# Expert 0's last tiles: tile 8 by products too, routing of tiles 6 and 7 and weight splits moved, idle products added

## The chip, the cores and the metric

One core of one Trainium2 chip runs the whole kernel in one launch. The metric is the device time of one launch in microseconds, as the median of several runs; before, that is 269.25 us over three runs (267.77 to 270.69).

## What is computed

32 images give 16 patch tokens each by a product of patches with a matrix, 32 text tokens join them, so there are 32 sequences of 48 tokens with 192 features (1536 tokens). One attention layer and one mixture-of-experts layer follow, each on a layer norm and with a residual.

```python
h = concat([patches(x) @ W + b + pos_emb, txt], axis=1)
h = h + attn(layernorm(h))             # 12 heads of 16, rope over all features, causal
xf = layernorm(h).reshape(1536, 192)
top_p, top_i = top_k(softmax(xf @ gate_w.T), 2)
w = top_p / sum(top_p)
pos = cumsum(onehot(top_i)) - 1        # place in the expert, in token order
keep = pos < 480                       # capacity; a later token is dropped
z = rmsnorm(2 * buf) * norm_w[e]       # buf: the expert's 480 rows
y = buf + (silu(z @ w13_g) * (z @ w13_u)) @ w2
h = h + w[0] * y[first choice] + w[1] * y[second choice]
```

The place of a token in its expert depends on all tokens ahead of it, so routing runs in the order of the tiles.

## The kernel before

The 1536 tokens are 12 tiles of 128 (t = 0 to 11). The attention runs in 16 iterations j over pairs of sequence pairs, with two more to drain (`for j in range(NPAIR + 2)`, once in each engine's program). All is written out by hand: each engine has its own instruction stream in program order, and semaphores are the only other order.

An iteration j has on TensorE: values of pair j-2 (L508), v product (L462), scores (L483), the turn of the attention of pair j-2 (L517), the turn of the probabilities (L491), and for some j the query/key product of a later tile (L437), its turn (turn_qk, L445 and L451), the turn of a normed tile (turn_x, L429) and the output projection of a finished tile (project, L527). VectorE divides (L1038, L1042), adds the residual (L1056), takes the moments of the second norm (L1062 to L1064), chooses the two experts (L1069, L1071), shifts the scores (L1028, L1030) and makes norm1 for turn_x (L999) and the rotation (L1010 to L1019). ScalarE copies out of PSUM and takes exponentials. GpSimd puts the rotated parts together and takes powers (L1320).

Tables at the head of the file say which tile or batch a step serves in iteration j. For routing there are batches of tiles: `BATCHES = [(0, 1, 2), (3, 4, 5), (6, 7, 8), (9,), (10, 11)]`. A batch goes through route (VectorE, one-hot of the choices, L1097 to L1102), gap (L1108, L1110; it waits for the power of the batch's last tile from GpSimd), positions (TensorE, prefix sums, L542 to L545), assign (VectorE, slot numbers, L1117 to L1126), weight (ScalarE, L849) and weights (GpSimd, L1342 to L1351). Then scatter(t) on GpSimd writes the 128 normed rows of a tile to their two slots in DRAM with two indirect DMAs (L1360). SyncE gathers an expert's 480 rows with one DMA (L390).

For expert 0 the last tiles do not go through DRAM. `LATE = 9`: once the rows of tiles 0 to 8 are written, expert 0's rows are gathered, scaled on ScalarE (L924) and brought into PSUM banks 4 and 5 by products with the identity (early_rows, L760 and L763). Tiles 9, 10 and 11 are added there by products of their normed rows (late_z) with a matrix that holds a one where token and slot meet (late_hot, last_hot; made on VectorE by a comparison with a row of slot numbers, L1137). For tile 9 that is one full f32 product in three pieces (late_product, L749), for tiles 10 and 11 the rows are split into a high and a low part (late_high on ScalarE, late_rest on GpSimd for tile 10 and on VectorE for tile 11) that use a faster product (last_product, L753). Their rows are scattered as well, for the other experts; expert 0's rows are read again for the final sum. All of it lies between the last pairs and expert 0 (about 115 to 136 us).

Then the experts run, each: prepare (ScalarE, L908 and L910, high part of z), z_rest (VectorE, L1234 and L1238), up (L661 to L669), silu and product, down (L697). The weights w13 of an expert are split into a high and a rest part: split_high on ScalarE (L866) and split_rest on VectorE (L1143, L1145, semaphore `s_wl`). Those of experts 0 and 1 are split in the pairs; split_rest(0, 0), (0, 1), (1, 0) and (1, 1) stand in iterations 12, 13, 14 and 15. expert(e) starts on TensorE when both parts are there:

```python
            def expert(e):
                pe.wait_ge(s_wl, 2 * (e + 1))
                pe.wait_ge(s_zh, 2 * e + 1)
```

turn(1), the transposes of expert 1's scaled rows (L648), stands near the end of expert 0. Expert 1's gather waits for all scatters (`s_late`).

## Time and profile before

| what | value |
|---|---|
| median of three runs | 269.25 us (267.77, 269.25, 270.69) |
| the profiled execution's own time | 267.94 us |
| its span, first to last instruction | 266.1 us |
| mean granted TensorE clock | 0.963 |

The profile is of one execution. Its span is 1.8 us shorter than its time, which also holds what lies around the instructions. PE is TensorE's matmuls, PEld its weight loads, DVE is VectorE, ACT ScalarE, POOL GpSimd, SP SyncE, which issues DMAs. Lxxx is the line of the kernel before. In a timeline a bracket at the end of a row says how long the engine stood idle ahead of it and what ended that.

### The profile page before, as it was taken

What the parts mean: (1) busy time and instruction counts of PE and PEld (TensorE: products, weight loads), DVE (VectorE), ACT (ScalarE), POOL (GpSimd) and SP (SyncE); (2) the same over time, 40 slices, a digit from 0 to 9 for tenths busy, and PEclk for the clock granted to TensorE, in tenths of its full rate; (3) what the DMA queues carried; (4) which work ended last, traced back from release to release, by engine and by line L of the source; (5) the groups of instructions that cost most, each with busy time, mean ns of one, the idle gap of its engine ahead of it and who ended that gap; (6) DMA issues with size and microseconds to landing.
All of it is one profiled execution on the core that took longest, in us unless ns stands there. A gap on an engine that the chain in (4) does not pass through costs nothing.

```text
span 266.1 us, 6003 instructions
## 1 busy us (share of the span) xinstructions
PE 234.9 (88%) x2243; PEld 199.9 (75%) x2244; DVE 166.6 (63%) x481; ACT 112.6 (42%) x249; POOL 133.6 (50%) x170
## 2 busy tenths in 40 slices
PE   6889999999999998755799999999999999999920
PEld 2767868777776876643478989898998989899920
DVE  6555769797877779957733585655748385654310
ACT  0122655556564677620342372544527071634100
POOL 0342424565657588577871073817355371808550
PEclk9999999999999999995799999999999999999975
DMA  6961499992013012112965994925546180513321
GB/s 228 302 230 24 116 208 220 227 193 70 16 49 122 2 34 66 48 51 59 286 177 123 209 221 58 246 28 175 97 134 141 51 217 13 97 14 35 36 30 14
DMA packets 27180, 31.05 MB, mean 117 GB/s; under 512 B 3212, under 2 KB 23504, under 8 KB 27151
## 3 DMA queue, kind: packets, MB, share of 16 engines
q1 hardware_dynamic: 19871, 24.61, 35.2%
q0 software_dynamic: 5760, 5.38, 12.2%
q10 hardware_dynamic: 1520, 0.67, 1.1%
q8 instruction: 18, 0.29, 0.5%
q14 instruction: 11, 0.09, 0.1%
HBM read 20.34 MB, written 10.08 MB: 114 GB/s over the span
## 4 chain that ended last, share of the span: by engine, by line
PE 70%; DVE 9%; DMA 6%; issue 5%; POOL 4%; ACT 3%; SPq 0%; POOLq 0%; DVEq 0%; ACTq 0%
PE bank L697 15%; PE scores L661 5%; PE scores L668 5%; PE scores L662 5%; PE scores L669 5%; PE scores L665 5%; PE bank L508 4%; PE bank L462 3%; PE bank L437 2%; PE bank L438 2%; PE bank L648 2%; PE scores L483 2%; DMA early<-in_tokw 2%; PE scores L491 2%; PE scores L445 2%
## 5 line engine op out<-in xcount | busy, mean ns | idle before, releaser
L1408 POOL DMA_INDIRECT out_rows<-blank,tok x32 | 55.7, 1741 | 62.2 <-DVE blank L1248 52.5
L937 ACT ACTIVATE blank<-scores 128x480 f32<-128x480 f32 (+1 forms) x36 | 18.9, 526 | 61.5 <-PE scores L669 61.5
L697 PE MATMUL bank<-w_sb,blank 128*120 128x192 f32 x256 | 43.3, 326 | 0.3 <-DVE blank L1259 0.3
L697 PEld LDWEIGHTS bank<-w_sb,blank 128*120 128x120 f32 x256 | 41.3, 183 | 0.6 <-issue 0.5
L1259 DVE TENSOR_TENSOR blank<-blank,scores 128x480 f32<-128x480 f32 (+1 forms) x36 | 21.6, 599 | 29.4 <-ACT blank L937 29.4
L1360 POOL DMA_INDIRECT slots<-rows,slot x24 | 25.0, 1041 | 9.9 <-issue 6.5
L661 PE MATMUL scores<-z0h,wah 128*128 128x480 f32 (+1 forms) x72 | 27.0, 376 | 0.0
L668 PE MATMUL scores<-z,wbh 128*128 128x480 f32 (+1 forms) x72 | 25.7, 357 | 0.0
L662 PE MATMUL scores<-z0h,wal 128*128 128x480 f32 (+1 forms) x72 | 25.6, 357 | 0.0
L669 PE MATMUL scores<-z,wbl 128*128 128x480 f32 (+1 forms) x72 | 25.6, 356 | 0.0
L665 PE MATMUL scores<-z0l,wah 128*128 128x480 f32 (+1 forms) x72 | 24.3, 355 | 0.0
L1248 DVE SCALAR_TENSOR_TENSOR blank<-bank,keys,blank 120x192 f32<-120x192 f32 x32 | 11.9, 413 | 19.6 <-PE bank L697 19.3
L1302 POOL TENSOR_TENSOR kk<-rc,rs 128x128 f32<-128x128 f32 x12 | 5.5, 458 | 25.2 <-DVE rs L1019 25.1
L822 ACT COPY vbd<-bank 48x192 f32<-48x192 f32 x32 | 10.2, 320 | 14.3 <-PE bank L462 13.8
L829 ACT ACTIVATE pr<-sm 128x576 f32<-128x576 f32 x16 | 11.0, 685 | 11.2 <-DVE sm L1030 11.2
L508 PEld LDWEIGHTS bank<-vbd,pT 128*64 128x64 f32 (+1 forms) x384 | 12.4, 130 | 3.8 <-issue 2.5
L462 PE MATMUL bank<-wv_sb,xT 65*48 65x96 f32 (+1 forms) x256 | 15.1, 249 | 0.0
L668 PEld LDWEIGHTS scores<-z,wbh 128*128 128x128 f32 x72 | 13.6, 188 | 2.1 <-DVE z L1238 0.4
L837 ACT COPY pT<-scores 128x336 f32<-128x336 f32 x32 | 12.5, 441 | 6.0 <-PE scores L491 5.9
L661 PEld LDWEIGHTS scores<-z0h,wah 128*128 128x128 f32 x72 | 13.6, 189 | 1.7 <-issue 0.4
L508 PE MATMUL bank<-vbd,pT 128*64 128x34 f32 (+1 forms) x384 | 14.2, 220 | 0.7 <-ACT pT L837 0.6
L665 PEld LDWEIGHTS scores<-z0l,wah 128*128 128x128 f32 x72 | 13.5, 188 | 1.7
(178 smaller groups left out, 508.1 us busy)
## 6 DMA issues: line engine op xcount, KB each, us to landing
early<-in_w SPq DMA_DIRECT2D x8, 512.0 KB, 4.9
early<-in_w SPq DMA_DIRECT2D x16, 256.0 KB, 6.5
keys<-slots SPq DMA_DIRECT2D x9, 378.8 KB, 7.9
w_sb<-in_w SPq DMA_DIRECT2D x8, 384.0 KB, 4.4
slots<-blank SPq DMA_DIRECT2D x1, 3030.0 KB, 18.5
early<-in_patches SPq DMA_DIRECT2D x4, 384.0 KB, 7.8
h_all<-in_hinit SPq DMA_DIRECT2D x1, 864.0 KB, 6.7
early<-in_tokw SPq DMA_DIRECT2D x1, 576.0 KB, 5.4
```

The source lines that it names most:

```text
L462: mm = pe.matmul(v_o[odd * HALF:odd * HALF + S, two * D // 2:(two + 1) * D // 2], xT[0:(P, D1 + 1)[n], n, g, lo + two * S:lo + (two + 1) * S],
L508: mm = pe.matmul(val_o[some, p * w:(p + 1) * w], pT[:, j % 2, p, some], vbd[:, j % 2, two, p, :, :].rearrange("p a b -> p (a b)"), start=T ...
L661: pe.matmul(o, wah[:, par, cols], z0h[:, par, some], start=True, stop=False)
L662: pe.matmul(o, wal[:, par, cols], z0h[:, par, some], start=False, stop=False)
L665: pe.matmul(o, wah[:, par, cols], z0l[:, par, some], start=False, stop=False)
L668: pe.matmul(o, wbh[:, par, cols], z1[:, par, some], start=False, stop=False)
L669: return pe.matmul(o, wbl[:, par, cols], z1[:, par, some], start=False, stop=True)
L697: mm = pe.matmul(o, hT[:, m, c * CR:(c + 1) * CR], w2_sb[:, par, m, :], start=(m == 0), stop=(m == MH - 1))
L937: act.activation(sg[:, i % 2, some], up_bank[2 * (i % 2)][:, some], ACT.Silu).then_inc(s_silu, 1)
L1259: dve.tensor_tensor(hT[:, i % MH, some], sg[:, i % 2, some], up_bank[2 * (i % 2) + 1][:, some], ALU.mult).then_inc(s_hT, 1)
L1360: pool.indirect_dma_start(out=slots, out_offset=bass.IndirectOffsetOnAxis(ap=slot[:, 2 * t + k:2 * t + k + 1], axis=0), in_=rows[:, t, :], ...
L1408: pool.indirect_dma_start(out=out, out_offset=bass.IndirectOffsetOnAxis(ap=tok[:, e, c:c + 1], axis=0), in_=yw[e % 2][:, c, :], in_offset= ...
```

## The change

What it does:

- Expert 0 reaches tile 8 by a product too: `LATE` is 8, the first gather waits for tiles 0 to 7, and there are two late tiles (8, 9) in front of the last two (10, 11). Batches are now (6, 7), (8, 9), (10, 11); small buffers get a place number `AT`.
- Tiles 6 and 7 are routed in iteration 13 and assigned in 14, in another PSUM bank. Their scatters stand in iterations 14 and 15; tile 8's stands in 16 on GpSimd, behind a wait for the first gather, as its slots are written for the other experts alone.
- The places of tiles 8 and 9 are made on ScalarE as relu(1 - |place - slot|), two passes each; those of 10 and 11 stay on VectorE. late_first(8) goes to GpSimd in iteration 15, late_first(10) from GpSimd to VectorE.
- split_rest(0, 1) moves behind the last norm2, split_rest(1, 0) and (1, 1) into expert 0. SyncE loads w13 of expert 3 behind the gathers instead of ahead of them.
- VectorE does norm1 and the rotation ahead of norm2, statistics and route. TensorE projects ahead of turn_qk in iterations 8 and 12.
- Idle products (a zero operand, 512 columns, their result overwritten): three in iteration 16, four and three in iteration 17; the two between the late products go.

```diff
-ROUTED = {6: 0, 10: 1, 14: 2, 16: 3}
+ROUTED = {6: 0, 10: 1, 13: 2, 16: 3}
-SCATTERED = {7: (0,), 8: (1,), 9: (2,), 11: (3,), 12: (4,), 13: (5,), 15: (6, 7), 16: (8,)}
-LATE = 9
+SCATTERED = {7: 0, 8: 1, 9: 2, 11: 3, 12: 4, 13: 5, 14: 6, 15: 7}
+LATE, LAST = 8, 10
-BATCHES = [(0, 1, 2), (3, 4, 5), (6, 7, 8), (9,), (10, 11)]
+BATCHES = [(0, 1, 2), (3, 4, 5), (6, 7), (8, 9), (10, 11)]
+AT = [0, 0, 0, 2, 0]
...
@@ sync
             sp.wait_ge(s_disp, 32 * LATE)
             gather(0)
             residual(9, NT)
-            for e in range(2, 4):
-                sp.wait_ge(s_wl, 2 * (e - 1))
-                load_w13(e)
+            sp.wait_ge(s_wl, 2)
+            load_w13(2)
...
             for e in range(2, E):
-                if e >= 4:
+                if e >= 3:
                     sp.wait_ge(s_wl, 2 * (e - 1))
                     load_w13(e)
...
@@ tensor
                 if j in ASSIGNED:
-                    positions(ASSIGNED[j], pos_o)
+                    positions(ASSIGNED[j], pos_o if ASSIGNED[j] < 2 else qk_o)
+                if j == NPAIR + 1:
+                    pe.wait_ge(s_sh, NPAIR)
+                if j >= NPAIR:
+                    pe.wait_ge(s_posr, 3)
+                    stay_warm(3 if j == NPAIR else 4, b4[:, :])
                 if j >= 2 and j not in MULTIPLIED:
                     attention(j)
+                if j == NPAIR + 1:
+                    stay_warm(3, b4[:, :])
...
+                if j in PROJECTED and j in TURNED and j not in MULTIPLIED:
+                    project(PROJECTED[j])
                 if j in TURNED:
...
-            pe.wait_ge(s_latez, 1)
-            pe.wait_ge(s_onehot, 1)
+            pe.wait_ge(s_latez, 2)
             pe.wait_ge(s_v, 2 * NPAIR)
-            late_product(0)
-            stay_warm(2)
+            pe.wait_ge(s_latehot, 1)
+            for n in range(2):
+                late_product(0, n)
             positions(4, late_pos)
-            late_product(1)
+            pe.wait_ge(s_latehot, 2)
+            for n in range(2):
+                late_product(1, n)
             pe.wait_ge(s_zn, 1)
...
@@ scalar
+            def late_places():
+                act.wait_ge(s_first, 1)
+                act.wait_ge(s_places, 16)
+                for i in range(2):
+                    act.activation(late_hot[:, i, :], places_sb, ACT.Abs, bias=first[:, AT[3] + i:AT[3] + i + 1],
+                                   scale=-1.0).then_inc(s_far, 1)
+                    act.wait_ge(s_far, i + 1)
+                    act.activation(late_hot[:, i, :], late_hot[:, i, :], ACT.Relu, bias=small_sb[:, ONE0:ONE0 + 1],
+                                   scale=-1.0).then_inc(s_latehot, 1)
...
+            late_places()
             for n in range(3):
                 act.wait_ge(s_nw[n], 16)
             act.wait_ge(s_zs[0], 16)
             for c in range(CC):
                 ins = act.mul(zn[:, c, 0:D], zs[:, 0, c, 0:D], zs[:, 0, c, RMS_COL:RMS_COL + 1])
-                if c == 1:
-                    late_high(10)
             ins.then_inc(s_zn, 1)
+            late_high(10)
             late_high(11)
...
@@ vector
-                if 12 <= j < 16:
-                    split_rest(*divmod(j - 12, 2))
+                if j == 12:
+                    split_rest(0, 0)
                 if j == NPAIR:
                     norm2(9)
                     assign(3, late_pos)
-            late_places(3)
+                    late_slots(3)
             residual(11)
             moments(11)
             choose(11)
             route(4)
+            late_first(10)
             late_first(11)
             gap(4)
             assign(4, late_pos)
-            late_places(4)
+            late_slots(4)
+            last_places()
             late_rest(11)
             norm2(10)
             norm2(11)
+            split_rest(0, 1)
...
-                    if more and e >= 1 and 1 <= i <= 2:
+                    if more and 1 <= i <= 2:
                         split_rest(e + 1, i - 1)
...
@@ gpsimd
-                if j in ROUTED and j < NPAIR:
+                if j in SCATTERED and j != 13:
+                    scatter(SCATTERED[j])
+                if j in ROUTED:
                     weights(ROUTED[j])
-                for t in SCATTERED.get(j, ()):
-                    scatter(t)
+                if j == 13:
+                    scatter(SCATTERED[j])
+                if j == NPAIR - 1:
+                    late_first(8)
                 if j == NPAIR:
                     late_first(9)
-                    weights(3)
-            late_first(10)
+                    pool.wait_ge(s_zs[0], 16)
+                    scatter(8)
             power2(11)
             late_rest(10)
-            pool.wait_ge(s_zs[0], 16)
             scatter(9)
             weights(4)
```

late_slots(b) is the first half of the old late_places (the smaller of a token's two slots), last_places its second half (the comparison) for tiles 10 and 11.

What stands on GpSimd from scatter(5) on, iterations 13 to 15, before (`slots<-rows,slot` is a scatter, `dev<-vp` a power, `total` to `rows<-wk` the weights):

```order
L1360 DMA slots<-rows,slot 3840x202 [waits rms_in_row,row_ready,weights_ready,slot_ready]
L1360 DMA slots<-rows,slot 3840x202
L1320 TENSOR_TENSOR dev<-vp,small_sb 128x3 [waits variance2_ready]
L1323 TENSOR_TENSOR rows<-dev 128x1 [waits rstd2_rms_ready]
L1342 TENSOR_SCALAR total<-ratio 128x3 [waits ratio_ready,hots_ready]
L1344 TENSOR_TENSOR wts<-total,small_sb 128x3 [waits share_step]
L1346 TENSOR_TENSOR wts<-wts,ratio 128x3 [waits share_step]
L1348 TENSOR_TENSOR wk<-hot,wts 128x48 [waits share_step]
L1351 TENSOR_TENSOR rows<-wk 128x3x8 [waits share_step]
L1360 DMA slots<-rows,slot 3840x202 [waits rms_in_row,row_ready,weights_ready,slot_ready]
L1360 DMA slots<-rows,slot 3840x202
```

and now:

```order
L1366 TENSOR_SCALAR total<-ratio 128x2 [waits ratio_ready,hots_ready]
L1368 TENSOR_TENSOR wts<-total,small_sb 128x2 [waits share_step]
L1370 TENSOR_TENSOR wts<-wts,ratio 128x2 [waits share_step]
L1372 TENSOR_TENSOR wk<-hot,wts 128x32 [waits share_step]
L1375 TENSOR_TENSOR rows<-wk 128x2x8 [waits share_step]
L1384 DMA slots<-rows,slot 3840x202 [waits rms_in_row,row_ready,weights_ready,slot_ready]
L1384 DMA slots<-rows,slot 3840x202
L1345 TENSOR_TENSOR dev<-vp,small_sb 128x3 [waits variance2_ready]
L1348 TENSOR_TENSOR rows<-dev 128x1 [waits rstd2_rms_ready]
L1384 DMA slots<-rows,slot 3840x202 [waits rms_in_row,row_ready,weights_ready,slot_ready]
L1384 DMA slots<-rows,slot 3840x202
```

The weights of tiles 6 and 7 have moved ahead of the scatter of tile 5, and the scatters of tiles 6 and 7 have the power of tile 8 ahead of them but no weights.

What stands on TensorE from the last turn of attention (`bank<-ident_sb,att`) to the early rows (`bank<-ident_sb,blank`), before (`bank<-blank,rs` is a late product, `idle_sb` an idle product, `hots` the positions of batch 4):

```order
L517 MATMUL bank<-ident_sb,att 128x112 [waits attention_ready,oT_ready,logits_ready,output_gate_copied]
L517 MATMUL bank<-ident_sb,att 128x112
L527 MATMUL bank<-wo_sb,oT 128x200 [waits logits_ready,oT_ready]
L528 MATMUL bank<-wo_sb,oT 128x200
L749 MATMUL bank<-blank,rs 128x480 [waits v_ready,late_places_ready,late_z_ready]
L416 MATMUL scores<-idle_sb 128x512 x2
L543 MATMUL scores<-hots,before_sb 128x8 [waits scores_shifted,positions_read,hots_ready]
L542 MATMUL scores<-hots,every_sb 128x8
L543 MATMUL scores<-hots,before_sb 128x8
L545 MATMUL scores<-hots,every_sb 128x8 x2
L749 MATMUL bank<-blank,rs 64x480 x2
L760 MATMUL bank<-ident_sb,blank 128x120 [waits z_scaled]
```

and now:

```order
L518 MATMUL bank<-ident_sb,att 128x112 [waits attention_ready,oT_ready,logits_ready,output_gate_copied]
L518 MATMUL bank<-ident_sb,att 128x112
L417 MATMUL bank<-idle_sb 128x512 x3
L528 MATMUL bank<-wo_sb,oT 128x200 [waits logits_ready,oT_ready]
L529 MATMUL bank<-wo_sb,oT 128x200
L759 MATMUL bank<-blank,rs 128x480 [waits late_places_ready,v_ready,late_z_ready]
L759 MATMUL bank<-blank,rs 64x480 x2
L544 MATMUL scores<-hots,before_sb 128x8 [waits scores_shifted,positions_read,hots_ready]
L543 MATMUL scores<-hots,every_sb 128x8
L544 MATMUL scores<-hots,before_sb 128x8
L546 MATMUL scores<-hots,every_sb 128x8 x2
L759 MATMUL bank<-blank,rs 128x480 [waits late_places_ready]
```

Three idle products have come between turn and projection, tile 8's whole product stands ahead of the positions, and tile 9's follows behind them with a wait of its own; the early rows come behind that.

What stands on VectorE in iteration 10 behind the shift of the scores, before (`rows` is norm2, `chosen` to `gapd` route and gap of batch 1, `xn` norm1, `gx`, `rc`, `rs` the rotation):

```order
L1075 TENSOR_SCALAR rows<-h_all,mv,dev 128x192 [waits rstd2_rms_ready]
L1097 CAST chosen<-choice 128x6 [waits choice_ready,weights_ready,slot_ready]
L1099 TENSOR_TENSOR hot<-small_sb,chosen 128x48 [waits vector_step_C]
L1102 TENSOR_TENSOR hots<-hot 128x24 [waits vector_step_C]
L1108 TENSOR_TENSOR gapd<-top 128x3
L1110 TENSOR_TENSOR gapd<-gapd,dev 128x3 [waits rstd2_rms_ready,vector_step_C]
L999 TENSOR_SCALAR xn<-h_all,mv,dev 128x192 [waits rstd1_ready,xn_turned]
L1010 TENSOR_SCALAR gx<-bank,dev 128x8 [waits q_ready,k_ready,qk_product]
L1013 TENSOR_TENSOR rc<-bank,rope_sb 128x384
L1019 TENSOR_TENSOR rs<-bank,rope_sb 128x192 x2
```

and now:

```order
L1018 TENSOR_SCALAR xn<-h_all,mv,dev 128x192 [waits rstd1_ready,xn_turned]
L1094 TENSOR_SCALAR rows<-h_all,mv,dev 128x192 [waits rstd2_rms_ready]
L1029 TENSOR_SCALAR gx<-bank,dev 128x8 [waits q_ready,k_ready,qk_product]
L1032 TENSOR_TENSOR rc<-bank,rope_sb 128x384
L1038 TENSOR_TENSOR rs<-bank,rope_sb 128x192 x2
L1116 CAST chosen<-choice 128x6 [waits choice_ready,weights_ready,slot_ready]
L1118 TENSOR_TENSOR hot<-small_sb,chosen 128x48 [waits vector_step_C]
L1121 TENSOR_TENSOR hots<-hot 128x24 [waits vector_step_C]
L1127 TENSOR_TENSOR gapd<-top 128x3
L1129 TENSOR_TENSOR gapd<-gapd,dev 128x3 [waits rstd2_rms_ready,vector_step_C]
```

norm1 is first now, and the rotation stands ahead of route and gap.

## Rows read from the trace of the kernel before

**Rows 1.** Chain of waits, 117 to 151 us: start us, us, what (five steps)

```profile
122.36 2.40 DMA slots<-rows,slot
124.77 3.72 DMA keys<-slots
...
130.53 2.06 PE bank L760 x8
...
134.16 1.94 PE bank L753 x8
...
149.21 0.82 PE bank L648 x8
```

**Rows 2.** Timeline of GpSimd: start us, us, instruction [idle before <-releaser]

```profile
109.07 0.83 POOL L1342 TENSOR_SCALAR total<-ratio 128x3 f32<-128x3 f32 x1 [1.16 <-ACT ratio L849]
...
113.71 1.62 POOL L1360 DMA_INDIRECT slots<-rows,slot  x1 [1.92 <-DVE rows L1075]
...
119.17 0.90 POOL L1320 TENSOR_TENSOR dev<-vp,small_sb 128x3 f32<-128x3 f32 x1
...
123.36 1.08 POOL L1326 TENSOR_SCALAR rs<-h_all,mv,dev 128x192 f32<-128x192 f32 x1
...
133.38 0.28 POOL L1342 TENSOR_SCALAR total<-ratio 128x2 f32<-128x2 f32 x1
...
136.20 1.08 POOL L1360 DMA_INDIRECT slots<-rows,slot  x1 [0.85 <-POOL rows L1351]
...
140.15 0.97 POOL L1360 DMA_INDIRECT slots<-rows,slot  x1 [0.30 <-issue]
```

**Rows 3.** Timeline of VectorE, 107 to 148 us, same columns

```profile
107.78 0.15 DVE L1097 CAST chosen<-choice 128x6 f32<-128x6 uint32 x1
...
108.58 1.22 DVE L1143 TENSOR_TENSOR wal<-early,wah 128x1024 fp32r<-128x1024 f32 x1
...
120.17 0.17 DVE L1110 TENSOR_TENSOR gapd<-gapd,dev 128x1 f32<-128x1 f32 x1 [2.99 <-POOL dev L1320]
...
125.39 0.36 DVE L1056 TENSOR_TENSOR h_all<-bank,h_all 128x192 f32<-128x192 f32 x1 [1.14 <-PE bank L528]
...
132.42 0.29 DVE L1087 TENSOR_TENSOR z0l<-rc,z0l 128x128 fp32r<-128x128 f32 x1
...
135.97 0.72 DVE L1234 SCALAR_TENSOR_TENSOR z0l<-bank,nw_sb,z0h 128x480 fp32r<-128x480 f32 x1 [2.52 <-ACT z0h L908]
...
146.60 0.95 DVE L1154 TENSOR_TENSOR blank<-keys 120x768 f32<-120x768 f32 x1
```

**Rows 4.** Windows of TensorE: granted clock (PEclk) in two single microseconds

```profile
core 0: us, PE busy (x), PEclk, DMA share, GB/s
121.00:122.00 1.00, 0.00 (x0) 0.50 0.00 0
128.00:129.00 1.00, 1.00 (x8) 1.00 1.07 367
```

**Rows 5.** Timeline of TensorE, five places between 61 and 129 us

```profile
61.70 0.41 PE L429 MATMUL bank<-ident_sb,xn 128*128 128x128 f32 x2 [0.67 <-issue]
...
96.58 0.66 PE L445 MATMUL scores<-ident_sb,kk 128*128 128x128 f32 x4 [0.64 <-ACT pT L837]
...
122.64 0.61 PE L517 MATMUL bank<-ident_sb,att 112*128 112x112 f32 x2 [4.32 <-DVE lg L1057]
...
125.15 1.80 PE L749 MATMUL bank<-blank,rs 128*128 128x480 f32 x2
...
128.03 1.03 PE L749 MATMUL bank<-blank,rs 128*64 128x480 f32 x4
```

**Rows 6.** Timeline of ScalarE: a pass over 480 columns in expert 0

```profile
138.80 0.57 ACT L937 ACTIVATE blank<-scores 128x480 f32<-128x480 f32 x1 [0.69 <-PE scores L669]
```

**Rows 7.** Landing times: row scatters (line 1360), then gathers (tile keys)

```profile
DMA to landing us min/median/max: 2.4/2.5/6.2
...
DMA to landing us min/median/max: 3.7/7.9/12.0
```

125 lines of the change are left out of this document (62 added, 63 removed).

## The prediction

> **What bounds the kernel now.** I read the chain of waits between 117 and 151 us first, then the timelines of GpSimd, VectorE and TensorE over the same stretch, and last the windows for the clock. Times without another word are on the clock of the profiled execution of before.
>
> From about 136 us TensorE works through eight experts almost without a gap, so the experts' end moves with their start. What can be won lies ahead of them, and the chain of waits shows where [rows 1]: a run of row scatters on GpSimd whose last one for tile 8 starts at 122.36 and lands in 2.40, the gather of expert 0's rows (3.72 more), the scaling on ScalarE, TensorE's products with these rows from 130.53, the products of the last tiles at 134.16, and the experts. GpSimd sets the date of that run. It stands idle 1.16 us for the weights of batch 2 and 1.92 us for tile 6, then issues five pairs of scatters, and the power that tile 9 needs comes only at 119.17, behind four of them [rows 2]. VectorE stands 2.99 us for this power [rows 3], and TensorE 4.32 us behind VectorE [rows 5]; in that stretch its granted clock falls to 0.50, the level of 1.2 GHz [rows 4].
>
> **Part 1, the attention pairs up to iteration 12.** The change puts norm1 and the rotation on VectorE ahead of norm2, of route and of the statistics. TensorE waits for xn 0.67 us at 61.70 [rows 5]; two more such waits, of about the same length, come in iterations 9 and 10. Batch 0 or 1 is routed just ahead of norm1 in two of the three. Route and gap take 108.58 - 107.78 = 0.80 us [rows 3], more than the wait, so two waits go, about 0.65 each; in iteration 9 only the norm2 ahead (some 0.3) moves away. In iterations 8 and 12 TensorE waits 0.64 us for pT ahead of turn_qk [rows 5]; the projection, whose operand is there and which takes about as long, now stands in that wait. The sum is 1.3 + 0.3 + 1.3 = 2.9 us if all of it passes to the end. VectorE has little slack in these iterations, so I take 2.2 and keep 0 and 2.9 as the ends.
>
> **Part 2, GpSimd from iteration 13 to the power of tile 9.** Tiles 6 and 7 are routed one iteration earlier, tile 8 leaves batch 2, and three of VectorE's weight splits (1.22 each) leave iterations 13 to 15. What goes from GpSimd: its idle 1.16 and 1.92 [rows 2], since the weights of tiles 6 and 7 are asked for directly behind power 7 and both scatters find their slots ready. Two of its instructions ran long while a split ran on VectorE: the first scatter took 1.62 and the share sum 0.83, against 0.97 for a later scatter and 0.28 for the share sum of another batch [rows 2]; 1.2 us go with that. What is added ahead of power 9 is late_first(8), priced by the same instruction for tile 9 at 1.08 [rows 2]. So power 9 starts at 119.17 - 3.08 - 1.2 + 1.1 = 116.0; I put 116.2, for a short wait for the ratio. VectorE reaches this wait some 2 us ahead of it, as its work for the pairs has got shorter by three splits, 3.6 us. So the wait of 2.99 shrinks to about 2 and ends 3.0 us earlier.
> The rule that bears on this: the Trainium skill, page "GPSIMD Engine Reference", section "Specifications", has GpSimd's way to memory shared with VectorE and contended by VectorE instructions with two SBUF inputs. A split is one of these, and the two long instructions agree. By that rule the new place of the split of expert 0's second half, beside the last scatters, lengthens GpSimd's tail; part 5 prices it from the rows of GpSimd alone.
>
> **Part 3, from there to the last tile's residual.** VectorE now has two tiles in batch 3, and the minimum of their slots (late_slots) stands ahead of divide(15): 0.4 more. So TensorE's last turn of attention comes 2.6 earlier. Idle products are put into the pairs: three and four where TensorE would wait anyway, at no cost, and three between that turn and the last projection. There they run beside ScalarE's copy of oT, and what sticks out is about 0.1 us at full clock and 0.7 at half. If the clock holds, everything there runs at full rate and some 0.8 us more are won; then residual 11 (125.39 before [rows 3]) comes at 122.1, else at 123.5. Between the two warm groups TensorE still waits about 3 us for VectorE, against 4.32 before [rows 5], so I expect the clock to fall again and to come back sooner, because the late products follow at once.
>
> **Part 4, tail to expert 0.** Gather 0 no longer waits for tile 8. The last scatter that it needs starts at about 114.2, lands at 116.6, and the rows are in at 120.4 (3.7 as in [rows 1]). The four scalings end at about 125, since ScalarE first makes the two places of tiles 8 and 9. That is four operations on 480 columns; ScalarE takes 0.57 for one that reads scores from PSUM [rows 6], so some 2.4 us, from 121.1 to 123.5. The Trainium skill, page "ScalarE: Activation LUTs", section "Rules for kernel authors", says to use VectorE and not ScalarE for relu and its like. By that rule one comparison on VectorE would do instead of two passes here; the row on VectorE decides what that is worth: the chain ends on VectorE, so the passes on idle ScalarE cost nothing unless TensorE runs out of other work.
> TensorE has the late products twice: 0.8 to 1.8 for the full one and 1.03 for its two halves [rows 5], so 1.9 at full and 3.5 at half clock are added, and two idle products go. From 122.3 it does both tiles' products, positions 4 and the early rows, and is done at 128.0 to 130.4. VectorE needs from residual 11 to the end of late_rest 7.3 before (125.39 to 132.71 [rows 3]), 1.4 of it waiting for power 11. That wait becomes about 0.7, as power 11 stands behind scatter 8 on GpSimd, but a second late_first (0.3) is added: about 6.5. So late_rest ends at 128.9 to 129.7, and the last products that started at 134.16 can start then. Behind it stand two norm2 (0.55) and the split of the second half (1.22), which before had been done in iteration 13; it ends at 130.7 to 131.5, and z_rest(0) starts behind it, against 135.97 before [rows 3]. The gain up to expert 0 is 5.3 with the clock kept, 4.4 without.
>
> **Part 5, expert 1.** Its rows come with the gather behind the last scatter, which started at 140.15 [rows 2]. In the new order GpSimd has at 117.1: weights 3 (2.6 with its wait), late_first(9) 1.1, scatter 8 (2.9), powers 10 and 11 (2.3), late_rest(10) 1.2, scatter 9 (2.4), weights 4 to the next scatter (136.20 - 133.38 = 2.8 [rows 2]) and three scatters (3.9). The sum is 19.2, so the last one starts at 136.3, or 136.9 if the split beside it costs 0.6: 3.3 to 3.9 earlier than before. Expert 1's scaling found its rows in at 146.60 [rows 3] and had 1.1 us to spare before turn(1) at 149.21 [rows 1]. So from turn(1) on no more than 4.4 to 5.0 can be kept. The splits of expert 1 in expert 0 (two of 1.22) fit between the products of hT, which each take far less of VectorE than TensorE needs for a step.
> The tail gives 4.3, and with part 1 the sum is 6.5: the profiled execution would take 267.94 - 6.5 = 261.4. The median of the three runs shown lies 1.3 above that execution (269.25), so by the median it is 262.75, and I take 262.5. A measurement of this kernel can tell about 1% from no change.
>
> **The rivals.**
> - (a) The pairs do not shrink: VectorE and ScalarE fill the gaps that TensorE loses, and only the tail's 4.3 stay. For it speaks that VectorE is busy for most of these iterations, so that it may be the next to bind; against it that TensorE's wait is the one that ended last there. 269.25 - 4.3 = 265.0.
> - (b) Gather 1 becomes the bound. A scatter's data land in 2.4 at best and 6.2 at worst [rows 7], and w13 of expert 2 is now loaded at the time of the last scatters. With 3.8 us more, the tail gives 0.6, and 269.25 - 2.2 - 0.6 = 266.4. Against it: before, w13 of two experts was in flight there.
> - (c) The clock stays at half through the whole tail, for the late products are longer. All of TensorE's work from 122.3 is then some 10.2 us (twice 3.3 for the late products, 3.6 for the early rows, whose first half took 2.06 at that clock [rows 1]), the last products start at 132.5, and the tail gives 1.6: 265.5. Against it: before, the clock came back at once when the late products ran, 1.00 at 128 to 129 [rows 4].
> - (d) Slower: scatter 8 waits on GpSimd for gather 0, and power 10 and 11, on which VectorE's last routing hangs, are queued behind it. A gather lands in 3.7 at best and 12.0 at worst [rows 7]. At 12.0 the rows come at 128.7, power 11 at 133, z_rest(0) at 138.2 instead of 135.97, expert 1 equally late: +2.2, and without part 1 it ends at 271.4. It decides from a landing of about 10 us on. Against it: gather 0 starts while little else moves, and it took 3.72.
>
> **How the numbers follow.** Forecast 0.62, (a) 0.13, (b) 0.09, (c) 0.12, (d) 0.04. The lower end takes 2.9 and 5.3 from the median and some more for a run at the low end of the three: 259.8. The upper end holds (a) and (c) and just (b): 266.5. All but (d) and a part of (b) and (a) lie more than 1% (2.7 us) below 269.25: faster 0.87, within 1% 0.09, slower 0.04.
>
> **What would show it.** Right: TensorE's waits for xn in iterations 6 and 10 and for pT in 8 and 12 are gone; VectorE's wait for the power of tile 9 ends 5 us earlier; the gather of expert 0 lands before late_slots' places are made; the last products wait for VectorE and no longer for the early rows; splits no longer lie beside the scatters of tiles 6 and 7; turn(1) about 6.5 earlier than 149.21. Wrong: a wait of TensorE at turn(1) of over 1 us, an idle time of GpSimd ahead of scatter 8 of more than 1 us, or a clock of 0.50 past 130 us.

## The result, and the profile after

The changed kernel takes 265.62 us (median of 20 runs, 263.94 to 268.3), the kernel before 268.86 us in runs on the same chip (20, from 267.19, with one at 594.46). The ratio is 0.9891 with a 95% interval of 0.9862 to 0.9919, so about 2.9 us are gained, where 6.5 had been forecast; the ratio goes by the fast runs alone, which is why it gives 2.9 and the two medians 3.2. The profiled execution of the changed kernel takes 265.72 us, with a span of 263.9 against 266.1 before and a mean granted clock of 0.976 against 0.963.

One caution first. Executions differ already ahead of iteration 0, and all later dates shift with that. The scores of iteration 0 are shifted on VectorE at 24.41 us in the profile of before, at 24.76 in that of after, and at 24.4 to 26.6 in the profiles of the experiments that dates are read from. Times below are as the profiles show them; where two profiles are compared to a few tenths, the time is counted "from iteration 0", with this date taken off (before 24.41, after 24.76).

The chain of waits of after, from the last attention to expert 1 (start us, us, what):

```profile
120.47 0.38 PE bank L518 x2
...
124.14 0.91 POOL dev L1345
125.31 0.90 POOL dev L1345
...
130.47 1.85 POOL wts L1368
...
138.01 3.25 DMA slots<-rows,slot
141.28 3.98 DMA keys<-slots
145.46 0.86 DVE blank L1176
...
146.71 1.04 PE bank L658 x8
```

Against [rows 1] the scatter and the gather in the chain are no longer those of tile 8 and expert 0 but the last scatter (138.01) and the gather of expert 1 (141.28). The chain goes from GpSimd through them straight into turn(1), with expert 0's products beside it and not in it. So in this execution the end is set by GpSimd's chain, and TensorE waits. Another execution of the same kernel (experiment 9) has TensorE's own chain ending last.

The timeline of GpSimd, after (start us, us, instruction [idle before <-releaser]):

```profile
97.22 1.91 POOL L1345 TENSOR_TENSOR dev<-vp,small_sb 128x3 f32<-128x3 f32 x1
...
104.00 0.23 POOL L1366 TENSOR_SCALAR total<-ratio 128x2 f32<-128x2 f32 x1 [0.41 <-ACT ratio L861]
...
106.59 1.11 POOL L1384 DMA_INDIRECT slots<-rows,slot  x1 [0.65 <-POOL rows L1375]
...
110.84 1.04 POOL L1384 DMA_INDIRECT slots<-rows,slot  x1 [0.67 <-DVE rows L1094]
...
115.75 1.04 POOL L1351 TENSOR_SCALAR rs<-h_all,mv,dev 128x192 f32<-128x192 f32 x1
116.76 0.90 POOL L1345 TENSOR_TENSOR dev<-vp,small_sb 128x3 f32<-128x3 f32 x1
...
121.73 1.11 POOL L1384 DMA_INDIRECT slots<-rows,slot  x1 [0.46 <-issue]
...
130.47 1.84 POOL L1368 TENSOR_TENSOR wts<-total,small_sb 128x2 f32<-128x2 f32 x1
...
138.01 1.84 POOL L1384 DMA_INDIRECT slots<-rows,slot  x1 [0.30 <-issue]
```

The idle 1.16 and 1.92 of [rows 2] are gone, but three short ones stay (0.41, 0.65, 0.67). The power for tile 9 starts at 116.76 (119.17 before). The first line and the last two belong together. The power for tile 6 takes 1.91 beside a weight split on VectorE at 97.16, where that for tile 9 takes 0.90. And at the end the power for the weights of batch 4 takes 1.84 where the same operation took 0.71 at 118.66, and the last scatter 1.84 where the three of its row group ahead took 0.97 to 1.10. Both start within 0.3 us of a split, as the timeline of VectorE, after, shows:

```profile
117.75 0.18 DVE L1129 TENSOR_TENSOR gapd<-gapd,dev 128x2 f32<-128x2 f32 x1 [2.83 <-POOL dev L1345]
...
122.90 0.36 DVE L1075 TENSOR_TENSOR h_all<-bank,h_all 128x192 f32<-128x192 f32 x1 [1.39 <-PE bank L529]
...
130.50 1.22 DVE L1167 TENSOR_TENSOR wbl<-early,wbh 128x1024 fp32r<-128x1024 f32 x1
131.64 0.72 DVE L1259 SCALAR_TENSOR_TENSOR z0l<-bank,nw_sb,z0h 128x480 fp32r<-128x480 f32 x1
...
137.79 1.22 DVE L1165 TENSOR_TENSOR wal<-early,wah 128x1024 fp32r<-128x1024 f32 x1
...
145.28 0.17 DVE L1174 CAST tok<-keys 120x4 uint32<-120x4 f32 x1 [3.05 <-DMA keys<-slots]
```

VectorE's wait for the power ends at 117.75 (120.17 in [rows 3]), the last residual comes at 122.90 (125.39), z_rest(0) at 131.64 (135.97). Then VectorE idles 3.05 us for the gather of expert 1; in [rows 3] the same place shows no wait. The timeline of TensorE, after:

```profile
62.40 0.87 PE L463 MATMUL bank<-wv_sb,xT 128*48 128x96 f32 x16 [0.37 <-ACT xT L816]
...
64.49 0.61 PE L484 MATMUL scores<-keys,qT 64*48 64x96 f32 x17 [0.81 <-issue]
...
120.47 0.38 PE L518 MATMUL bank<-ident_sb,att 112*128 112x112 f32 x2 [3.49 <-DVE lg L1076]
...
122.67 3.00 PE L759 MATMUL bank<-blank,rs 128*128 128x480 f32 x6
...
129.73 0.48 PE L763 MATMUL bank<-last_hot,z0h 128*128 128x480 f32 x1
...
146.71 1.04 PE L658 MATMUL bank<-ident_sb,blank 120*128 120x120 f32 x8 [1.86 <-DVE blank L1177]
```

The wait for xn of [rows 5] at the end of iteration 6 is gone, but right behind it, in iteration 7, TensorE now waits 0.37 us for the copy of xT, and then it stops for 0.81 in the middle of the scores, between two products of the same operands; the profile names no engine and no transfer as the cause. Expert 0's first product starts at 131.78 (136.09 before), 4.3 earlier; turn(1), after a wait of 1.86, only 2.3 to 2.5 earlier (149.05 to 149.21 before, without a wait). Some 2.0 us that had been won are given back inside expert 0. The windows of TensorE's clock, after (us, then share and count of PE, PEld, DVE, ACT and POOL, PEclk, DMA share, GB/s):

```profile
121.00:122.00 1.00, 1.00 (x6) 0.75 (x5) 0.48 (x4) 0.97 (x3) 0.54 (x2) 0.69 0.00 0
124.00:125.00 1.00, 1.00 (x3) 0.30 (x4) 0.80 (x6) 1.00 (x4) 0.98 (x2) 0.60 0.74 238
125.00:126.00 1.00, 1.00 (x10) 0.40 (x7) 0.47 (x3) 0.68 (x3) 0.92 (x3) 1.00 0.49 148
```

The clock falls to 0.50 only between 121 and 125 and stays at 1.00 from there; [rows 4] had 0.50 at 121 already.

### The profile page after: what moved, and what is told of

It reads as the page before. It is cut to its first block, busy times and chain, and to the rows that moved or that the text cites. A ratio compares the mean times of both kernels' runs of the same rounds, so it can differ in the third digit from the quotient of the medians.

```text
span 263.9 us, 6034 instructions
## 1 busy us (share of the span) xinstructions
PE 237.7 (90%) x2257; PEld 199.7 (76%) x2257; DVE 167.9 (64%) x481; ACT 115.0 (44%) x253; POOL 134.9 (51%) x170
## 4 chain that ended last, share of the span: by engine, by line
PE 56%; DVE 14%; POOL 10%; issue 7%; DMA 6%; ACT 3%; SPq 0%; POOLq 0%; DVEq 0%
PE bank L707 14%; PE scores L671 4%; PE scores L679 4%; PE scores L678 4%; PE scores L672 4%; PE scores L675 4%; POOL slots L1384 4%; PE bank L658 2%; PE bank L509 2%; DMA early<-in_tokw 2%; POOL dev L1345 2%; DVE mx L1047 2%; PE bank L463 2%; DVE sm L1049 2%; PE bank L438 2%
## 5 line engine op out<-in xcount | busy, mean ns | idle before, releaser
L1435 POOL DMA_INDIRECT out_rows<-blank,tok x32 | 56.4, 1761 | 60.6 <-DVE blank L1273 44.5
L1384 POOL DMA_INDIRECT slots<-rows,slot x24 | 25.6, 1068 | 8.9 <-issue 6.8
L679 PEld LDWEIGHTS scores<-z,wbl 128*128 128x128 f32 x72 | 13.6, 189 | 1.6
```

The costliest lines, as they stand in the source:

```text
L679: return pe.matmul(o, wbl[:, par, cols], z1[:, par, some], start=False, stop=True)
L1384: pool.indirect_dma_start(out=slots, out_offset=bass.IndirectOffsetOnAxis(ap=slot[:, 2 * t + k:2 * t + k + 1], axis=0), in_=rows[:, t, :], ...
L1435: pool.indirect_dma_start(out=out, out_offset=bass.IndirectOffsetOnAxis(ap=tok[:, e, c:c + 1], axis=0), in_=yw[e % 2][:, c, :], in_offset= ...
```

## The experiments

Ratios are to the kernel before in the same session, with 95% intervals. For the changed kernel the number to compare with is 0.9891 [0.9862, 0.9919]. Experiments 1 to 8 ran on one chip, 9 to 12 on another, each with the kernel before beside them.

**1. Part 1 alone, in the kernel before.** VectorE's order of steps and project ahead of turn_qk as in the changed kernel, nothing else:

```diff
@@ vector: the old order of the steps out, the changed kernel's in
+                if j in X_TURNED:
+                    norm1(X_TURNED[j][-1])
                 if j - 2 in PROJECTED and j <= NPAIR:
                     norm2(PROJECTED[j - 2])
+                if j in MULTIPLIED:
+                    rotate(MULTIPLIED[j])
...
@@ tensor
+                if j in PROJECTED and j in TURNED and j not in MULTIPLIED:
+                    project(PROJECTED[j])
```

> The kernel before with part 1 of the change alone (norm1 and rotation first on VectorE, projection ahead of turn_qk in iterations 8 and 12). Theory V (VectorE itself binds these iterations, TensorE's waits are only its echo): within 0.6 us of before, ratio 0.998 to 1.001, and the scores of iteration 13 are shifted at the same time as before within 0.5 us. Theory P (the prediction's: TensorE's waits ended last): 2.2 us faster, ratio 0.992.

Measured: 267.29 against 268.85 us, 0.9945 [0.9905, 0.9984], so 1.5 us (0.4 to 2.6). Iteration 13 comes 1.5 earlier from iteration 0 on, and so does the power of tile 9. There is no stop in the scores of iteration 7. But VectorE already waits for expert 1's rows ahead of turn(1), and TensorE 0.48 us behind it, so the gather is the bound even there (timeline of VectorE):

```profile
145.96 0.17 DVE L1154 CAST tok<-keys 120x4 uint32<-120x4 f32 x1 [1.66 <-DMA keys<-slots]
```

**2. The changed kernel without part 1** (the same edit taken back).

> The changed kernel with the old order of the pairs on VectorE and TensorE. Theory V: within 0.6 us of the changed kernel, ratio to before 0.987 to 0.992. Theory P: 2.2 us slower than the changed kernel, ratio to before 0.997.

Measured: 266.54, 0.9921 [0.9887, 0.9956]. It stands 0.8 us above the changed kernel, less than the intervals can tell apart. From iteration 0 the power of tile 9 comes 92.6 us on, against 94.8 before and 92.0 in the changed kernel: the new tail brings 2.1 at that place, part 1 brings 0.6 more on top, though alone it brought 1.5. TensorE's waits for xn are back (0.66 at the end of iteration 6), the stop in iteration 7 is gone, though TensorE's instructions are the same up to there. TensorE does not wait at turn(1) in this profile: its clock is at 0.50 from 123 to 129, and from the power of tile 9 to expert 0's first product it takes 16.7 us, hardly less than before (16.9).

**3. Expert 1's splits one step later.** They stand behind steps 2 and 3 of expert 0, behind GpSimd's last scatter:

```diff
+                    if more and (2 <= i <= 3 if e == 0 else 1 <= i <= 2):
+                        split_rest(e + 1, i - (2 if e == 0 else 1))
                     if more and i == (0 if e else MH - 1):
                         scale(e + 1)
-                    if more and 1 <= i <= 2:
-                        split_rest(e + 1, i - 1)
```

> The changed kernel with the splits of expert 1's weights one step later in expert 0 (behind steps 2 and 3 in place of 1 and 2), so that none lies beside the last scatter. Theory C (a split on VectorE with two operands in memory slows GpSimd beside it, and gather 1 binds at turn(1)): the last scatter takes 1.0 in place of 1.84, gather 1 lands 0.9 earlier, TensorE's wait of 1.86 at turn(1) shrinks to about 1.0, and the kernel gains 0.9 us (ratio to before 0.986). Rival D (the landing is late because of w13 of expert 2 in the same queues): the scatter is faster, the landing and the wait stay within 0.3.

Measured: 265.57, 0.9887 [0.9836, 0.9938]. The last scatter is short again. Timeline of GpSimd, then of VectorE:

```profile
138.00 0.98 POOL L1384 DMA_INDIRECT slots<-rows,slot  x1 [0.30 <-issue]
...
144.52 0.17 DVE L1174 CAST tok<-keys 120x4 uint32<-120x4 f32 x1 [0.43 <-DMA keys<-slots]
```

So the split beside the scatter is what lengthened it: its data are in 2.39 us after its start (3.25 in the changed kernel), and the gather is issued 0.87 earlier (140.41 for 141.28). VectorE finds the rows at 144.52 instead of 145.28. That its wait shrinks from 3.05 to 0.43 is for the most part not the gather's doing, as the two splits now fill the time in which it waited. The split of expert 0's second half still costs GpSimd something: it starts with the share sum here (130.19), which takes 1.28 where it took 0.30, and the power behind it is short (0.72). In the time it shows nothing that can be told: this execution's expert 0 started 0.7 later (132.45), with the clock low for longer, and with turn(1) at 145.94 behind a wait of 0.37 both bounds lie close together.

**4. No idle products in the last pairs** (the ten of iterations 16 and 17 out).

```diff
-                    stay_warm(3 if j == NPAIR else 4, b4[:, :])
...
-                if j == NPAIR + 1:
-                    stay_warm(3, b4[:, :])
```

> The changed kernel without its ten idle products. Theory: they pay for themselves only through the clock. If they hold or bring back the clock, without them the clock is at 0.50 for longer in 116 to 126 us and expert 0 starts 0.5 to 1.5 later, but turn(1) waits for gather 1 in any case, so the kernel is 0 to 0.6 us slower. Rival: they do nothing for the clock and the three ahead of the projection stick out by 0.1 to 0.7, so without them expert 0 starts that much earlier.

Measured: 265.48, 0.9886 [0.9838, 0.9935]. The clock is at 0.50 from 119 on to 125, longer than with them in the profile above, and the last residual comes at 123.51 instead of 122.90, but the kernel is not slower. That fall is not the idle products' alone to decide: in the profile of experiment 3, which has them, the clock was at 0.50 from 119 to 125 too. The last scatter, apart from the split here, takes 0.97, and turn(1) still waits 0.52 for its rows.

**5. Tile 8's two scatters left out.** The rows of tile 8 then are missing in the experts other than 0, and expert 1's gather waits for two scatters fewer.

```diff
-            sp.wait_ge(s_late, 32 * (NT - LATE))
+            sp.wait_ge(s_late, 32 * (NT - LATE - 1))
...
                     late_first(9)
                     pool.wait_ge(s_zs[0], 16)
-                    scatter(8)
```

> The changed kernel without the scatter of tile 8's rows (its two writes are left out, so the experts other than 0 miss them; the wait for gather 0 stays). Theory G (GpSimd's queue sets gather 1, and gather 1 sets turn(1)): GpSimd has 2.4 to 2.9 us less ahead of the last scatter, VectorE's wait of 0.75 for the power of tile 11 goes too, TensorE no longer waits at turn(1), and turn(1) comes 1.9 to 2.6 us earlier than in the changed kernel: ratio to before 0.980 to 0.984. Rival: the gather is late for another reason (DMA queues), then at most 0.7 us are gained, ratio 0.987.

Measured: 264.99 against 269.13, 0.9839 [0.9795, 0.9882]; 1.4 us below the changed kernel by the ratios, with overlapping intervals. GpSimd has about 2.4 us less to issue, and yet the last scatter, counted from iteration 0, is at 113.1 where it was at 113.25. The timeline of GpSimd shows where the work went:

```profile
122.75 0.88 POOL L1345 TENSOR_TENSOR dev<-vp,small_sb 128x3 f32<-128x3 f32 x1
...
126.47 0.85 POOL L1345 TENSOR_TENSOR dev<-vp,small_sb 128x3 f32<-128x3 f32 x1 [2.56 <-DVE vp L1083]
```

It turned into a wait of 2.56 for the moments of tile 11, whose residual came late: TensorE's clock was at 0.50 from 121 to 127 in this execution. GpSimd's queue and the last residual are two bounds of nearly the same date. Turn(1) comes at 121.0 from iteration 0, 0.9 earlier than in the changed kernel and not the 1.9 to 2.6 that were expected, though the ratio is as expected; the gain in date is that of a last scatter which takes 0.98, apart from the split.

**6. Power of tile 10 ahead of scatter 8** (scatter 8 moves behind the power in iteration 17).

```diff
                 if j - 1 in PROJECTED:
                     power2(PROJECTED[j - 1])
+                if j == NPAIR + 1:
+                    pool.wait_ge(s_zs[0], 16)
+                    scatter(8)
...
-                    pool.wait_ge(s_zs[0], 16)
-                    scatter(8)
```

> The changed kernel with the power of tile 10 ahead of scatter 8 on GpSimd. Theory G: VectorE's wait for the power of tile 11 (0.75) goes and expert 0 starts 0.5 earlier, but the scatters come no earlier, so the wait at turn(1) grows by as much and the time stays within 0.3 us of the changed kernel. Rival (expert 0's start still counts in full): 0.6 us faster.

Measured: 265.83, 0.9894 [0.9847, 0.9941]. The clock stays at 1.00 through the tail and the last residual comes at 121.98, but the power of tile 11 still lies behind scatter 8, and VectorE's wait for it is 1.54 where it was 0.75. So expert 0 starts no earlier (107.2 from iteration 0 on, 107.0 in the changed kernel), which was not expected. Turn(1) stands at 146.74 behind a wait of 2.00, with the last scatter at 137.94 and 1.81 long.

**7. late_first(8) on VectorE instead of GpSimd** (in iteration 15).

```diff
@@ vector
+                if j == NPAIR - 1:
+                    dve.tensor_scalar(late_z[0], h_all[:, 8, :], mv2[:, 0, 0:1], dev2[:, 8, 1:2],
+                                      ALU.subtract, ALU.mult).then_inc(s_latez, 1)
@@ gpsimd
-                if j == NPAIR - 1:
-                    late_first(8)
```

> The changed kernel with the first-stage rows of tile 8 (late_first(8)) made on VectorE in iteration 15, where it stands idle 1.12 us, in place of GpSimd. Theory G: the power of tile 9 comes 1.0 earlier (115.7), VectorE's wait of 2.83 becomes 1.8, and expert 0, the last scatter and turn(1) all come 1.0 earlier: 1.0 us faster, ratio to before 0.985 to 0.986. Rival V (VectorE's own work sets the date): 0.3 or less.

Measured: 266.03, 0.9888 [0.9841, 0.9935]. The expected gain of about 1 us did not come. The power of tile 9 is earlier (115.32) and so is the last residual (120.83), but GpSimd's timeline then reads:

```profile
121.83 1.11 POOL L1387 DMA_INDIRECT slots<-rows,slot  x1 [1.97 <-DMA keys<-slots]
...
125.36 0.91 POOL L1348 TENSOR_TENSOR dev<-vp,small_sb 128x3 f32<-128x3 f32 x1
```

Scatter 8 waits 1.97 for gather 0, which is issued when it was (117.27), and powers 10 and 11 queue behind it as late as before (124.24 and 125.36, for 124.14 and 125.27 in the changed kernel). This is the mechanism of rival (d), at a small size.

**8. Edits 3, 6 and 7 together.**

> The changed kernel with all three: late_first(8) on VectorE, the power of tile 10 ahead of scatter 8, the splits of expert 1 behind steps 2 and 3. Theory G: expert 0 starts 1.5 earlier and gather 1 lands 1.0 to 1.9 earlier, so 1.0 to 1.9 us faster than the changed kernel, ratio to before 0.982 to 0.986, with a wait of 1 to 2 us left at turn(1).

Measured: 263.72 against 269.13, 0.9796 [0.9758, 0.9834]: 5.5 us below the kernel before, and the interval lies below that of the changed kernel. Timeline of GpSimd, then of TensorE:

```profile
122.10 0.86 POOL L1348 TENSOR_TENSOR dev<-vp,small_sb 128x3 f32<-128x3 f32 x1
...
124.07 1.10 POOL L1387 DMA_INDIRECT slots<-rows,slot  x1 [0.83 <-DMA keys<-slots]
...
139.18 0.97 POOL L1387 DMA_INDIRECT slots<-rows,slot  x1 [0.30 <-issue]
...
147.14 1.04 PE L658 MATMUL bank<-ident_sb,blank 120*128 120x120 f32 x8 [1.18 <-DVE blank L1177]
```

Power 10 now lies ahead of the wait for the gather, and the last scatter is short. From iteration 0 it starts at 112.6 (113.25 in the changed kernel), and turn(1) at 120.55 (121.95; 124.64 before). This profiled execution took 266.17, the most of its six runs, as its iteration 0 came 1.8 later than in the changed kernel's; so only dates from there on are compared. They show 1.4 of the 2.6 us by which the ratios differ, which is within the intervals.

**9. The changed kernel once more**, for the spread of its profile.

> The changed kernel once more, to stand beside the others of this set: ratio to before 0.986 to 0.992, a stop of TensorE of 0.7 to 0.8 us in the middle of the scores of iteration 7 that no semaphore explains, and a wait of 1 to 2 us at turn(1).

Measured: 267.28 (12 runs) against 269.59, 0.9903 [0.9861, 0.9944]. The stop of iteration 7 is at the same product but 0.16 us long, power 9 comes 3.2 earlier than before from iteration 0 on (2.8 in the first profile), and the last scatter, apart from the split this time, takes 0.97. The clock is at 0.50 from 123 to 129, expert 0 starts at 108.3 from iteration 0 (107.0 in the first profile), and turn(1) has no wait, where one of 1 to 2 us had been expected. Its chain of waits goes through ScalarE's two passes for a late place and TensorE's late products:

```profile
121.55 0.71 ACT blank L867
122.28 0.70 ACT blank L870
123.12 3.74 PE bank L759 x6
127.08 2.98 PE bank L759 x6
```

The late products take 3.74 and 2.98 us here, with the clock at 0.50 for nearly all of them; in the first profile it is 3.00 and 2.01. Turn(1) still comes at 121.3 from iteration 0, earlier than in the first profile (121.95). So either chain can end last in this kernel, GpSimd's by 1.86 us in one profile and TensorE's in the other.

**10. The stop: the same idle work at the start in twice as many products.** Twelve more products, 24 instructions with their weight loads, stand ahead of all the rest:

```diff
-            stay_warm(12)
+            for _ in range(24):
+                pe.matmul(sc[0][:, 0, 0:256], idle_sb[:, 0:P], idle_sb[:, 0:256], start=True, stop=True)
```

> The changed kernel with the twelve idle products at the start cut into twenty-four of 256 columns: the same columns, but 24 TensorE instructions more (12 products and their weight loads) ahead of everything. Theory F (the stop in iteration 7 is TensorE waiting for its next block of code, so it is tied to a place in the program): the stop moves to about 24 instructions earlier in the stream, near the end of the v product of iteration 7, and is of the same order (0.5 to 1.0). Rival (a data wait of the scores): it stays behind the seventh product of the scores. The time is within 0.5 us of the changed kernel in both cases.

Measured: 267.72, 0.9933 [0.9888, 0.9978], which is 0.8 us above experiment 9 by the ratios, within the intervals. Timeline of TensorE:

```profile
46.81 0.26 PE L492 MATMUL scores<-ident_sb,pr 112*128 112x112 f32 x1 [1.23 <-issue]
...
65.28 0.24 PE L463 MATMUL bank<-wv_sb,xT 65*48 65x96 f32 x1 [0.65 <-issue]
65.59 0.67 PE L484 MATMUL scores<-keys,qT 64*48 64x96 f32 x24
```

The 24 scores run without a stop. It stands ahead of the last v product, and from there to the old place (one v product, four of the mask, seven of the scores) are 12 products: just as many as were added. A second stop of 1.23 has come at 46.81, and turn(1) waits 0.74. So the stop belongs to a place counted in instructions, not to an operand.

**11. The three splits moved, in the kernel before** (and w13 of expert 3 loaded later).

```diff
-                if 12 <= j < 16:
-                    split_rest(*divmod(j - 12, 2))
+                if j == 12:
+                    split_rest(0, 0)
...
+            split_rest(0, 1)
...
-                    if more and e >= 1 and 1 <= i <= 2:
+                    if more and 1 <= i <= 2:
```

> The kernel before with the three weight splits moved as in the change, and nothing else. Theory G: GpSimd loses the two long instructions (1.2 us) and VectorE 3.6 us of work, but tile 6 still waits for its slot at the same place, so the power of tile 9 comes 1.5 to 2.5 earlier than 119.17 and the last scatter that gather 0 needs too; the early rows start 1.5 to 2.5 earlier, and expert 0 waits for the split at the end at most 0.3: ratio to before 0.991 to 0.995. Rival: the part is worth nothing without the earlier routing of tiles 6 and 7, ratio 0.997 or more.

Measured: 266.8 (13 runs), 0.9924 [0.9891, 0.9958]: 2.0 us, by this edit alone. Its profiled execution took 273.29 us, the most of all its runs, so no date is read from its trace. But it has a stop of 0.78 in iteration 7, at the same product of the scores as in the changed kernel, and with the old order of the pairs: the new order is not what brings the stop.

**12. The combined kernel without idle products** (edits 8 and 4).

> The combined version (tile 8's rows on VectorE in iteration 15, power of tile 10 ahead of scatter 8, splits of expert 1 one step later) without the ten idle products. If they hold the clock there (its profile showed 1.00 throughout), without them the clock falls to 0.50 around 120 to 126 us and expert 0 starts 1 us later: 0.5 to 1.0 us slower than combined, ratio to before 0.982 to 0.984. Rival: no difference, 0.980.

Measured: 264.35, 0.9852 [0.9804, 0.9899]. The clock falls to 0.50 at 118 to 124, where the combined kernel had 1.00 throughout, and the intervals of the two overlap: the ratios differ by 1.5 us, on two chips, and these runs can't tell that from nothing. From iteration 0 turn(1) comes at 120.0, no later than in the combined kernel (120.55).

## Why the prediction was partly wrong

The sign was right and so was what moves which way up to expert 0; the size was 2.9 instead of 6.5. That 265.6 lies inside 259.8 to 266.5 says little, as the range holds the rivals, and this is where (a) with 265.0 and (c) with 265.5 stood. The table goes by the steps of the prediction, counted from iteration 0, for the first profile and for that of experiment 9. Where the prediction's sum leaves part 1 out, its 2.2 is added.

| date | predicted earlier by | measured | experiment 9 |
|---|---|---|---|
| power of tile 9 | 2.2 + 3.0 = 5.2 | 2.8 | 3.2 |
| expert 0's first product | 6.6 to 7.5 | 4.7 | 3.35 |
| last scatter | 2.2 + 3.3 to 3.9 = 5.5 to 6.1 | 2.5 | 2.9 |
| turn(1) | 6.5 | 2.7 | 3.35 |

So two things failed: the date of the power of tile 9, 2.0 to 2.4 us short in both profiles (parts 1 and 2), and what comes behind it, GpSimd's stretch in the first profile (part 5) and the clock in the other (part 4). A small slip stands in the sum itself: its 4.3 for the tail lies below both of its own bounds (4.4 to 5.3 at expert 0, 4.4 to 5.0 at expert 1's gather).

**Part 1 was sized too high here.** Of the 2.2 us, 1.5 came when it stood alone (interval 0.4 to 2.6) and 1.0 by iteration 13 of the changed kernel, of which GpSimd, whose queue sets the rest, saw 0.4 (its power for tile 6). The waits for xn and pT went as forecast. But the sum took each wait as won in full. The next one stands right behind: ScalarE's copy of xT, 0.37 in iteration 7, with two more of 0.28 and 0.26 later. And the stop in iteration 7 cost about 0.5 more. In the profiles with the new order, iteration 13 comes 76.0 to 76.1 us after iteration 0 where the stop is 0 to 0.25 (three profiles), 76.3 where it is 0.52, and 76.5 to 76.9 where it is 0.70 to 0.81 (six). The prediction's own rival (a), "VectorE and ScalarE fill the gaps that TensorE loses", described half of this.

**Part 2 was a little too high.** The gain at the power of tile 9 is 2.1 without part 1, against 3.0. The long instructions of the row scatter and the share sum went as said (1.62 to 1.04, 0.83 to 0.23), and late_first(8) took 1.04 for 1.08. What was missed are the short idle times that remain or come anew ahead of weights and scatters, 0.41, 0.65 and 0.67, of which the sum had 0.2. A part of these 1.5 us was made good by a third instruction that had been long beside a split and that the prediction did not count, the one that writes tile 7's power into its rows (0.80 before, at 103.36, and 0.20 now).

**Part 3 held.** From the power of tile 9 to the last residual it takes 122.90 - 116.76 = 6.14; the prediction's 122.1 to 123.5 behind 116.2 is 5.9 to 7.3. Before it took 6.22, so hardly anything was won in it. TensorE's wait ahead of the last attention was 3.49 for "about 3". The clock fell and came back with the late products, at 125.

**Part 4 held in one profile and not in the other.** From the power of tile 9 to expert 0's first product 1.9 us were gained in the first (16.92 before, 15.02 after), of 1.4 with the clock at half and 2.3 with it kept in the forecast. In experiment 9, with the clock at 0.50 until 129, it is 16.81: nothing was gained, where the forecast had 1.4 for the half clock. ScalarE's four passes take 2.7 us for 2.4 (0.70 each, for 0.57 by the row from PSUM), and they did not come for nothing: TensorE's late products wait for the second of them 0.41 in experiment 9 and 0.47 in 6, 7 and 8. The rows of gather 0 were there before them. VectorE takes 7.1 us from the last residual to the end of late_rest (122.90 to 130.0) for "about 6.5": the wait for power 11 is 0.75 as forecast, but the two instructions of gap take 0.41 and 0.38 where they took 0.15 and 0.16 before. Of "what would show it", three readings missed: the last products start at 129.73 right behind the early rows on TensorE and wait for no one, VectorE's wait for the power of tile 9 ends 2.4 us earlier and not 5, and turn(1) 2.3 to 2.5 and not 6.5. And one sign of being wrong came, a wait of TensorE at turn(1) of over 1 us.

**Part 5 is the step that failed in the first profile.** It had the right bound: from turn(1) on no more can be kept than the gather of expert 1 allows, 4.4 to 5.0, or 7.2 at most with part 1. Its terms were short in three places. GpSimd's stretch from the power of tile 9 to the last scatter is 21.25 us, not 20.1; 1.13 of this is the power for the weights, 1.84 beside the split of the second half for 0.71 apart from it. The data of the last scatter, which itself lay beside the next split, are in after 3.25 and not 2.4. And the chain starts at a power of tile 9 that is 2.4 late. 7.2 - 1.15 - 0.85 - 2.4 = 2.8, against 2.7 measured. So rival (b), gather 1 as the bound at 266.4, is what happened in this profile, though not by its mechanism: it looked for a slow transfer, and the gather itself took 3.98, where before the rows of expert 1 were in by 3.97 after the issue (142.55 to 146.52). What made it late was GpSimd. How much time this step cost by itself is not shown: experiment 3 took the scatter's share of it back, and its ratio can't be told from that of the changed kernel; only together with two other edits did it show (experiment 8).

That contention had been seen in part 2 and taken as a gain there; at its new place the split of expert 0's second half was priced at 0.6 and left out of the sum, and the split in expert 0, which came to lie beside the last scatter, was not priced at all. The prediction quotes the Trainium skill, page "GPSIMD Engine Reference", section "Specifications", for it: GpSimd shares its way to memory with VectorE and contends with VectorE's instructions that have two SBUF inputs. The traces agree: 1.84 for 0.71, 1.84 for 0.97, and 0.98 again once the split is moved away (experiment 3). By that rule a split moved along GpSimd's critical queue should be counted at each new place, here about 2.0 us for two of them.

**What the rest of the change did.** The splits' move brought 2.0 us by itself (experiment 11), part 1 1.5 by itself, and the whole 2.9. The two add up to 3.5, but with intervals of 1.1 to 2.9 and 0.4 to 2.6 that can't be told from 2.9. What else the change does, tile 8 by products, the earlier routing, the places on ScalarE and the idle products, shows no worth in time: the changed kernel without part 1 has 0.9921 (experiment 2), and the splits' move alone 0.9924 (experiment 11). Experiments 3 and 7 each moved the dates that they aimed at and no time that can be told, experiment 6 neither, and together they gained another 1% (0.9796 for 0.9891). That fits two chains that bind in turn. The ten idle products show no worth either (experiments 4 and 12). Rival (c), a half clock through the tail, did not happen in the first profile; the profile of experiment 9 had it until 129, and that kernel's ratio is 0.9903.

**Still open.** What sets the length of the stop, 0 to 0.81 at the same place. Why the clock stays at 0.50 until 125 in one profile of the changed kernel and until 129 in the other, and so how often which chain ends last: there are two profiles of this kernel. And how the 2.0 of experiment 11 arises, since its trace can't be used for dates.

## What to carry to other kernels

When a critical chain is shortened, write down the second chain that meets it behind the gain, and price every term of it again at its new place, contention included; here two chains ended within about two microseconds of each other, in either order, so single repairs measured as nothing and three together as 1%. Profile the result more than once before naming the chain that binds. Measure the parts of a large change one by one, too: here one simple part alone measured two thirds of the gain. A wait that goes is worth at most its distance to the next one on that engine, and less where the engine that decides the end has a queue of its own. A move that unburdens one queue from a neighbour's long instruction puts that instruction beside something else: look up beside what.

## What the runs showed of the hardware

A small GpSimd operation on 128x2 elements took 0.71 us apart from and 1.84 us beside an f32 operation of VectorE with two inputs of 128x1024 (itself 1.22, no longer than elsewhere), and the issue of an indirect scatter 0.97 and 1.84: that price fell on GpSimd and was 0.9 to 1.1 us. It also goes the other way. In the profile of after, VectorE's two instructions of gap, 0.15 and 0.18 at 114.77 and 117.75, took 0.41 and 0.38 beside two of GpSimd with two inputs of 128x128 (timelines of GpSimd, then of VectorE):

```profile
126.44 0.50 POOL L1357 TENSOR_TENSOR z<-rc,z0h 128x128 fp32r<-128x128 f32 x1
126.91 0.45 POOL L1358 TENSOR_TENSOR z<-rc,z0h 128x128 fp32r<-128x128 f32 x1
...
126.55 0.41 DVE L1127 TENSOR_TENSOR gapd<-top 128x2 f32<-128x2 f32 x1
...
127.00 0.38 DVE L1129 TENSOR_TENSOR gapd<-gapd,dev 128x2 f32<-128x2 f32 x1
```

TensorE stopped without a releaser for 0.16 to 1.23 us, and the one stop that could be followed moved by just the number of instructions inserted. Instruction fetch would look like this; the page of after has it as a queue of its own (queue and kind, packets, MB, share):

```profile
q8 instruction: 18, 0.29, 0.5%
```

0.29 MB in 18 packets are 16 KB each. The Trainium skill, page "Runtime: NRT & Kernel Launch", section "Instruction fetch mechanics", says that code comes in blocks of 16 KiB, 256 instructions, and that crossing a block is mostly hidden. The packets agree with the block; the stops, if they are the fetch, were not hidden. That they are is argued from the place alone, as no run delayed a fetch by itself. Against too simple a reading: one such packet passes in the kernel before as well, between 61.0 and 61.5 us (61.5 and 62.0 in after), and there TensorE does not stop. Nor does the profile say whose code a packet holds.
